# A down projection turned to hidden-by-token layout, with gates applied on GpSimd through DRAM-broadcast rows, and a new order of work in two attention stages

## The diff under test

In the first layer, the down projection now has the weights as the stationary operand and 512 tokens as the moving one, so the hidden values come out with the expert features on the partitions: eight products of a sequence (two groups of tokens, four blocks of features), with the bias and relu in one ScalarE instruction each. Four of them stand before the first chunk, one in each of chunks 0 to 3. The transposes of the gated hidden tile (`hg`) and the VectorE bias and gate instructions are gone. The gates are turned as before, one group of their rows is copied to SBUF, written to DRAM, read back broadcast over 64 partitions for each half of the experts into `g_wide`, and GpSimd multiplies the hidden tile of a chunk by it. The up projection of a chunk moves ahead of its output product. The two products with the carried state stand together, ahead of the value products. Scores come before values in each chunk, and the transposed output uses the bank of the turned keys. At the end of the first layer the chunks of the normalised activations are turned in pairs for chunks 0 to 5, the first four of them being normalised one chunk earlier. The top-two search stands at the end of the previous sequence's program on VectorE. In the second layer the window values are turned one part after each of the first chunks, always in bank 7, the second low-rank product moves into chunk 0, and the attention bias follows the third shifted score of a chunk.

```diff
+    hidden_t = (qx_flat[:, 8 * P:8 * P + EB // P * 512].rearrange("p (j t) -> p j t", j=EB // P),
+                attn2[:].rearrange("p c d -> p (c d)").rearrange("p (j t) -> p j t", j=EB // P))
+    gate_rows = low_t[32:64, HALF:HALF + S]
...
-    turn_banks = (0, 3, 4, 6, 0, 3, 0, 7)
-    turn_freed = (0, 0, 0, 0, 1, 2, 5, 6)
-    gate_banks = (1, 7)
+    pair_turn_banks = (2, 1, 3)
+    turn_banks = {6: 0, 7: 7}
+    gate_banks = (1, 0)
+    output_banks = (1, 1, 1, 1, 1, 1, 1, 7)
+    up_banks = (2, 2, 2, 2, 2, 2, 2, 5)
...
+                    for g in range(NG):
+                        sp.wait_ge(s["gx_ok"], at("gx_ok", g + 1))
+                        sp.dma_start(gate_dram[g], gate_rows[8:8 + E, g * 512:(g + 1) * 512]).then_inc(s["gw_ok"], 16)
+                        sp.wait_ge(s["gw_ok"], at("gw_ok", 16 * (g + 1)))
+                        if g:
+                            sp.wait_ge(s["hm_ok"], at("hm_ok", 4))
+                        for e in range(2):
+                            rows = gate_dram[g].rearrange("(j e) t -> e j t", e=2)[e]
+                            sp.dma_start(g_wide[e * BN:(e + 1) * BN], rows.partition_broadcast(BN)).then_inc(s["gl_ok"], 16)
...
+                    def hidden_gated(c):
+                        g, cols = c // 4, slice(c % 4 * P, (c % 4 + 1) * P)
+                        pool.wait_ge(s["hr_ok"], at("hr_ok", 4 * (g + 1)))
+                        pool.wait_ge(s["gl_ok"], at("gl_ok", 32 * (g + 1)))
+                        nc.gpsimd.tensor_tensor(hidden_t[g][:, :, cols], hidden_t[g][:, :, cols], g_wide[:, :, cols], ALU.mult)\
+                          .then_inc(s["hm_ok"], 1)
...
+                            hidden_gated(c + 1)
...
+                    def experts_relu(i):
+                        g, j = i // 4, i % 4
+                        act.wait_ge(s["hp_ok"], at("hp_ok", i + 1))
+                        if i == 4:
+                            act.wait_ge(s["gkl_ok"], at("gkl_ok", NC // 2))
+                        nc.scalar.activation(hidden_t[g][:, j, :], bank[5 if g else j][:], ACT.Relu, bias=b_down[:, j:j + 1])\
+                          .then_inc(s["hr_ok"], 1)
+                    experts_relu(0)
+                    experts_relu(1)
+                    first_queries_keys(4)
+                    first_queries_keys(5)
+                    experts_relu(2)
+                    experts_relu(3)
+                    for b in range(NG):
+                        act.wait_ge(s["gtp_ok"], at("gtp_ok", b + 1))
+                        nc.scalar.copy(gate_rows[:, b * 512:(b + 1) * 512], bank[gate_banks[b]][32:64, :]).then_inc(s["gx_ok"], 1)
...
+                        else:
+                            pair_turned(0)
+                            pair_turned(1)
+                        def experts_gate():
+                            act.wait_ge(s["f_ok"], at("f_ok", c + 1))
+                            if c:
+                                act.wait_ge(s["f1_ok"], at("f1_ok", c))
+                            nc.scalar.activation(tanh_f[:], bank[up_banks[c]][:, 0:D], ACT.Tanh, scale=0.25).then_inc(s["tf_ok"], 1)
                         if c + 1 < NC:
+                            experts_gate()
                             decays(c + 1)
...
-                        act.wait_ge(s["hgtp_ok"], at("hgtp_ok", c + 1))
-                        if c:
-                            act.wait_ge(s["f_ok"], at("f_ok", c))
-                        nc.scalar.copy(hgt[:], bank[2][:].rearrange("p (j t) -> p j t", t=P)).then_inc(s["hgt_ok"], 1)
-                        if c == NC - 1:
-                            for b in range(4):
-                                chunk_turned(b)
-                        act.wait_ge(s["f_ok"], at("f_ok", c + 1))
-                        if c:
-                            act.wait_ge(s["f1_ok"], at("f1_ok", c))
-                        nc.scalar.activation(tanh_f[:], bank[5][:, 0:D], ACT.Tanh, scale=0.25).then_inc(s["tf_ok"], 1)
+                        if c < 4:
+                            experts_relu(4 + c)
+                        if c + 1 == NC:
+                            experts_gate()
...
-                    middle_state(0)
-                    for c in range(NC):
-                        dve.wait_ge(s["tg_ok"], at("tg_ok", c + 1))
+                    def decayed_values(c):
+                        dve.wait_ge(s["vg_ok"], at("vg_ok", c + 1))
                         dve.wait_ge(s["din_ok"], at("din_ok", c + 1))
                         if c:
                             dve.wait_ge(s["ds_ok"], at("ds_ok", c))
...
                             vt[:, :, 0:4:3, :], bank[0][:, 0:D].rearrange("p (j e d) -> p j e d", e=2, d=DH),
                             decay_in[:, c % 2, :].rearrange("p (j e d) -> p j e d", e=2, d=DH), ALU.mult)\
                           .then_inc(s["vt_ok"], 1)
+                    def output_gate(c):
+                        dve.wait_ge(s["tg_ok"], at("tg_ok", c + 1))
                         if c >= 2:
                             dve.wait_ge(s["y_ok"], at("y_ok", c - 1))
                         nc.vector.scalar_tensor_tensor(silu_g[:, c % 2, :], tanh_g[:], 1.0, bank[0][:, D:2 * D],
                                                        ALU.add, ALU.mult).then_inc(s["sg_ok"], 1)
-                        for j in range(4):
+                    def experts_gate(c):
+                        dve.wait_ge(s["tf_ok"], at("tf_ok", c + 1))
+                        nc.vector.scalar_tensor_tensor(f_gates[:, c % 2, :], tanh_f[:], 1.0, bank[up_banks[c]][:, 0:D],
+                                                       ALU.add, ALU.mult).then_inc(s["f1_ok"], 1)
+                    middle_state(0)
+                    for c in range(NC):
+                        for j in range(3):
                             causal_scores(c, j)
+                        dve.wait_ge(s["tg_ok"], at("tg_ok", c + 1))
+                        decayed_values(c)
+                        causal_scores(c, 3)
+                        output_gate(c)
                         if c:
                             gated_output(c - 1)
-                        dve.wait_ge(s["hp_ok"], at("hp_ok", c + 1))
-                        if c:
-                            dve.wait_ge(s["hg_ok"], at("hg_ok", c))
-                        nc.vector.tensor_add(hb[:], bank[2][:], bc_down[:]).then_inc(s["hb_ok"], 1)
-                        dve.wait_ge(s["hb_ok"], at("hb_ok", c + 1))
-                        if c:
-                            dve.wait_ge(s["hgtp_ok"], at("hgtp_ok", c))
-                        nc.vector.scalar_tensor_tensor(
-                            hg[:].rearrange("p (e b) -> p e b", e=E), hb[:].rearrange("p (e b) -> p e b", e=E), 0.0,
-                            g_all[:, c, :].unsqueeze(2).broadcast_to([P, E, BN]), ALU.max, ALU.mult)\
-                          .then_inc(s["hg_ok"], 1)
+                        if c + 1 < NC:
+                            experts_gate(c)
+                        if c == NC - 2:
+                            dve.wait_ge(s["rs2"], at("rs2", 1))
+                            for b in range(4):
+                                normalise2(b)
                         if c + 1 < NC:
                             dve.wait_ge(s["ds_ok"], at("ds_ok", c + 1))
...
                               .then_inc(s["state_ok"], 1)
                         else:
-                            dve.wait_ge(s["rs2"], at("rs2", 1))
-                            for b in range(NC - 2):
+                            dve.wait_ge(s["rs2"], at("rs2", 2))
+                            for b in range(4, NC - 2):
                                 normalise2(b)
-                        if c:
-                            finish_chunk(c - 1)
                         dve.wait_ge(s["otok_ok"], at("otok_ok", c + 1))
                         dve.wait_ge(s["dout_ok"], at("dout_ok", c + 1))
                         if c:
...
                         nc.vector.bn_stats(o_stats[:], o_tok[:]).then_inc(s["ost_ok"], 1)
                         dve.wait_ge(s["ost_ok"], at("ost_ok", 2 * c + 1))
                         nc.vector.bn_aggr(o_mom[:], o_stats[:]).then_inc(s["ost_ok"], 1)
-                        dve.wait_ge(s["tf_ok"], at("tf_ok", c + 1))
-                        nc.vector.scalar_tensor_tensor(f_gate[:], tanh_f[:], 1.0, bank[5][:, 0:D], ALU.add, ALU.mult)\
-                          .then_inc(s["f1_ok"], 1)
-                        if c == NC - 1:
-                            dve.wait_ge(s["rs2"], at("rs2", 2))
+                        if c:
+                            finish_chunk(c - 1)
+                        if c + 1 < NC:
+                            middle_state(c + 1)
+                        else:
+                            experts_gate(c)
+                        normalise_output(c)
+                        if c + 1 == NC:
+                            dve.wait_ge(s["rs2"], at("rs2", 3))
                             normalise2(NC - 2)
-                        else:
```

(149 more changed lines are left out.)

164 lines of the change are left out of this document (91 added, 73 removed).

## The program it belongs to

```python
def layer0_attn(x, Wq, Wk, Wv, Wg, Wgk1, Wgk2, bgk2, gamma, beta, Wout):
    gk = log_sigmoid(x @ Wgk1 @ Wgk2 + bgk2) / 16.0        # q, k, v, gk: 16 heads of 16
    def step(state, inp):
        state = state * exp(gt)[..., None] + vt[..., None] * kt[..., None, :]
        return state, einsum('bhvk,bhk->bhv', state, qt)
    out = layernorm(scan(step)) * gamma + beta
    return (out * silu(x @ Wg)) @ Wout

def layer0_ffn(x, w_gate, Wd, bd, Wu, bu):                 # 8 experts, bottleneck 64, top 2
    gates = softmax of the two largest of x @ w_gate, 0 for the other experts
    h = relu(einsum('td,edb->teb', x, Wd) + bd)
    y = 0.5 * (einsum('teb,ebd->ted', h, Wu) + bu)
    return einsum('te,ted->td', gates, y)

def layer1_attn(x, ...):   # 16 query heads, 2 key heads, window of 64 keys around the query
    return softmax(q @ k_win) @ v_win @ Wo + bo

def layer1_ffn(x, ...):    # ternary weights, relu squared, plus a low-rank path
    ...

x = x + layer0_attn(layernorm(x)) * silu(layer0_ffn(layernorm(x)))
x = x + layer1_attn(layernorm(x)) * silu(layer1_ffn(layernorm(x)))
```

## Baseline

| what | value |
|---|---|
| time, median of 3 (lowest to highest) | 3802.44 us (3802.12 to 3804.59) |
| profiled execution, its own time | 3803.47 us |
| its span in the trace | 3801.7 us |
| TensorE matmul busy | 3562.5 us (94%), 35,196 instructions |
| VectorE busy | 2682.4 us (71%) |
| ScalarE busy | 1898.2 us (50%) |
| GpSimd busy | 1084.9 us (29%) |
| granted TensorE clock | 0.9 or more of full speed in every slice |
| DMA | 63.37 MB, 17 GB/s on average |

### One profiled run, no edit

How to read it: one execution, slowest core, us unless ns; L and a number is a source line. 1 busy time by engine, 2 the same in 40 slices (tenths; PEclk the granted TensorE clock), 3 DMA queues, 4 the chain that set the end, 5 groups by cost and what they waited for, 6 DMA issues and landing times.

```text
span 3801.7 us, 90111 instructions
## 1 busy us (share of the span) xinstructions
PE 3562.5 (94%) x35196; PEld 2363.2 (62%) x35196; DVE 2682.4 (71%) x6255; ACT 1898.2 (50%) x4311; POOL 1084.9 (29%) x1329
## 2 busy tenths in 40 slices
PE   3999999999999999999989999999999999999999
PEld 2666666666666666666656666666666566666666
DVE  4767677677767767677666776767767777676767
ACT  2264462645536365363643736446264553635536
POOL 3323233232322313223222232323323232231322
PEclk9999999999999999999999999999999999999999
DMA  3000010000100000000000100001000010000000
GB/s 87 1 13 23 2 35 1 14 22 2 34 1 18 18 13 23 2 28 8 13 24 1 31 5 13 23 2 35 1 14 22 2 34 1 17 19 13 23 2 24
DMA packets 72718, 63.37 MB, mean 17 GB/s; under 512 B 18032, under 2 KB 71904, under 8 KB 72288
## 3 DMA queue, kind: packets, MB, share of 16 engines
q1 hardware_dynamic: 72288, 57.52, 5.0%
HBM read 40.72 MB, written 16.78 MB: 15 GB/s over the span
## 4 chain that ended last, share of the span: by engine, by line
PE 19%; issue 14%; POOL 7%; DVE 5%; ACT 5%; POOLq 0%; ACTq 0%; DVEq 0%
PE bank L1587 2%; PE bank L1682 2%; PE bank L1545 2%; PE bank L1699 2%; PE bank L1601 2%; ACT am L933 1%; POOL qx L719 1%; POOL o_rstd L732 1%; POOL o_gam L735 1%; PE bank L1629 1%; DVE am L1141 1%; POOL o_bet L739 1%; POOL end_mask L770 1%; PE bank L386 1%; PE bank L1363 1%
## 5 line engine op out<-in xcount | busy, mean ns | idle before, releaser
L791 POOL TENSOR_TENSOR qx<-qx 128x512 f32<-128x512 f32 x256 | 278.4, 1092 | 677.8 <-ACT qx L1009 676.9
L1329 DVE TENSOR_TENSOR sq_lo<-qx,sq_hi 128x512 fp32r<-128x512 f32 x256 | 208.1, 813 | 198.6 <-ACT sq_hi L988 198.1
L1141 DVE TENSOR_TENSOR am<-bank,causal 128x512 f32<-128x512 f32 x512 | 316.9, 680 | 17.3 <-PE bank L1443 17.3
L1253 DVE TENSOR_REDUCE row_max<-bank 128x4 f32<-128x384 f32 x512 | 270.6, 549 | 79.4 <-PE bank L1587 74.5
L728 POOL TENSOR_SCALAR o_veps<-o_mom 128x1 f32<-128x1 f32 x128 | 28.6, 223 | 881.3 <-DVE o_mom L1211 879.0
L1363 PE MATMUL bank<-w_down,xt 128*128 128x512 f32 x512 | 252.2, 615 | 0.0
L1520 PE MATMUL bank<-w_up,hgt 128*128 128x256 f32 x1024 | 246.2, 381 | 3.6 <-ACT hgt L883 3.6
L1363 PE MATMUL bank<-w_vg,xt 128*128 128x512 f32 x512 | 240.8, 593 | 0.0
L1699 PE MATMUL bank<-sq_hi,pj_t 128*128 128x512 f32 x512 | 214.9, 420 | 16.3 <-DVE sq_lo L1329 9.7
L1260 DVE TENSOR_TENSOR am<-bank,row_max 128x384 f32<-128x384 f32 x384 | 213.9, 557 | 13.2
L830 ACT ACTIVATE decay_in<-bank 128x256 f32<-128x256 f32 x128 | 49.2, 384 | 340.1 <-PE bank L1396 339.9
(11 more groups left out here) (252 smaller groups left out, 8958.0 us busy)
## 6 DMA issues: line engine op xcount, KB each, us to landing
qt<-in_L_attn_x SPq DMA_DIRECT2D x136, 128.0 KB, 2.2
x<-in_L_attn_x SPq DMA_DIRECT2D x128, 128.0 KB, 2.3
out<-x SPq DMA_DIRECT2D x128, 128.0 KB, 1.7
x<-in_L_ffn_w_fc SPq DMA_DIRECT2D x1, 1024.0 KB, 5.5
attn<-in_L_ffn_w_proj SPq DMA_DIRECT2D x1, 1024.0 KB, 7.8
w_up<-in_L_ffn_Wu SPq DMA_DIRECT2D x1, 512.0 KB, 5.9
w_down<-in_L_ffn_Wd SPq DMA_DIRECT2D x2, 256.0 KB, 3.5
w_vg<-in_L_attn_Wv SPq DMA_DIRECT2D x1, 256.0 KB, 4.5
```

What stands on the lines that cost most here:

```text
L791: nc.gpsimd.tensor_tensor(sq[:, n % 3, :], relu[:, n % 3, :], relu[:, n % 3, :], ALU.mult)\
L1141: nc.vector.tensor_tensor(am_tiles[:, :, j], bank[3 + j][:].rearrange("p (f e t) -> p f e t", f=2, e=2), causal[:].unsqueeze(1).unsqueeze( ...
L1253: nc.vector.tensor_reduce(row_max[:, j, :], scored, AX.X, ALU.max, negate=(j == 0))\
L1329: nc.vector.tensor_tensor(sq_lo[:, n % 3, :], sq[:, n % 3, :], sq_hi[:, n % 3, :].bitcast(F32), ALU.subtract)\
```

## Timing with the edit

The edit saved 2.3% of the run time.

| what | before | after |
|---|---|---|
| time, median (lowest to highest) | 3802.81 us (3802.12 to 3804.59) | 3715.9 us (3712.91 to 3720.18) |
| ratio after to before | | 0.9771 (0.9759 to 0.9783) |
| span of the profiled execution | 3801.7 us | 3711.4 us |
| TensorE busy, instructions | 3562.5 us, 35,196 | 3420.2 us, 34,684 |
| VectorE busy | 2682.4 us | 2515.5 us |

The changed kernel is 86.9 us faster, 5.4 us a sequence. The forecast was 131 us by its sum, 132 us by its time (3,670 us, range 3,590 to 3,765).

A forecast was written before the change was run, and what follows sets the result against it. TensorE was taken to bound the first attention's chunks; 7.7 + 2.5 + 1 - 3 = 8.2 us a sequence, 131 us over 16 sequences, gave 3,670 us, with a range of 3,590 to 3,765 us.

The forecast's parts named there:

- TensorE bounds the chunk, VectorE and GpSimd don't: First attention: a chunk takes about 12.45 us, TensorE issuing almost without a break; VectorE has about 9.2 us, GpSimd 4.1 us.
- A chunk loses 1.1 us: First attention: transposes 0.65 us, masked-score wait about 0.4, grouped state products 0.1; some 1.1 us a chunk, 7.7 over seven.
- Waits at the end of the first layer and in the second attention give 2 to 3 us: Waits of 1.05 and 1.27 us around the last chunk, 0.93 at second-attention value turns, get other work: 2 to 3 us.
- The gates' way through DRAM costs 3 us a sequence: Chunk 0's up projection waits for gates about 10 us; TensorE has some 7 us of other work: 3 us stall a sequence.
- The down projection moved into the opening fills 1 us of idle time: Opening of a sequence: the down projection moved there fills about 1 us of idle time.

## Looking back

### Why the prediction was right in direction and its gain half too large

The change makes the kernel 86.9 us faster (3802.81 to 3715.9 us), where 131 us were forecast, because TensorE's queue set the length of a chunk in the first attention and the change makes that queue shorter: chunks 1 to 3 (of 0 to 7) took 12.48 us each and take 10.83, though they still hold one down projection. Over six chunks of a sequence that is 9.1 us. About 2.5 us of it are lost again in the other stages, and some 15 us of the whole in the clock and at the start of the two loop turns.

- **TensorE bounds the chunk, VectorE and GpSimd don't: right in the middle, not at the end.** Two VectorE sums of 512 elements were added in each chunk, in place of the 1.37 us of bias and gate instructions that are gone; they took more, 2.37 us in chunks 1, 2, 4 and 6 and 3.2 us in chunk 5. Chunks 1 to 4 kept their 10.83 and 9.18 us to the hundredth; chunks 5 and 6 grew by 1.44 and 1.96 us, and the whole kernel took 3802.93 us. The late chunks lost their down projection and came near to VectorE's own time, and the last one waits 2.28 us for masked scores in the changed kernel.
- **A chunk loses 1.1 us: too small, it was 1.64 us.** The forecast had 0.65 us for the transposes, 0.4 us for a wait and 0.1 us for the state products in one group. Putting the products apart again cost 0.33 us a chunk (and with the slow clock in the last chunk 46.7 us in all), three times the forecast term: two more changes between products of 128 columns of weights and those of 32 cost queue time. Putting four transposes back cost 0.44 us a chunk and 56.8 us in all. What is left of 1.64 us, 0.87 us, is for the most part waits: 0.31 us ahead of the output products, 0.11 us inside their first pair, 0.2 us at the transposes, which the forecast had counted as their work, and 0.18 us between the state update and the output projection, each read from the timelines and not tried by itself. So 0.77 of the 1.64 us is shown by runs, and for the rest the cause stays open between the new order of work and the VectorE instructions that are gone. The Trainium skill, TensorEngine Tiling (Array Packing), Key Properties, says that a change of tiling mode drains the engine; the trace agrees, with 1.88 us against 1.55 us for the same state and value products in two groups and in one.
- **Waits at the end of the first layer and in the second attention give 2 to 3 us: wrong, this is the step that failed.** They were seen as gaps that other work fills. But the work moved to them was less than the work moved away (no scores, cumulating products or down projection stand there any more), and the engines that end them, VectorE with the masked scores, GpSimd with the reciprocal roots, became no earlier. The waits of 1.05, 0.46 and 1.27 us became 2.28, 1.33 and 0.82 us. The change also put four normalisations, 2.00 us on VectorE, ahead of the masked scores of the last chunk. In the second attention the 0.93 us became 0.92 us for another tile; that part of the change alone took 3806.49 us against 3803.7 us. From the last values to the end of the second attention the kernel now takes 0.74 us a sequence more than before, with the same work counted, where 2 to 3 us less were forecast.
- **The search for the top two was not in the sum, and costs 1.2 us a sequence.** It stands on VectorE ahead of the last feed-forward gates, and TensorE's last transposes wait for these 0.24 and 0.81 us. Moved behind them, the last stage fell from 54.67 to 53.47 us.
- **The gates' way through DRAM costs 3 us a sequence: right in kind, 2.25 us in size.** The two broadcasts, 1,024 KB together, took 6.66 us, where the forecast had the 5.5 us of one plain load of 1,024 KB; the write before them took 1.46 us instead of 2.2. With the rows of the first four chunks loaded from elsewhere, chunk 0 fell from 12.77 to 10.52 us and the kernel to 3675.34 us.
- **The down projection moved into the opening fills 1 us of idle time: about that much was filled, but not there.** From the first keys to the first values (the opening) took 12.89 us, with the added and moved work (four down projections, 1.72 us each, and one chunk's scores, 1.07 us) 20.84, and it took 21.34: nothing was filled, as a wait of 0.75 us went and one of 1.12 us for the keys came. With the gates of the first four chunks loaded from elsewhere, chunk 0 took 10.52 us instead of the 12.71 before the change. The transposes and the grouped state products are 0.77 us of these 2.19; the largest part of the rest is the wait of 1.08 us ahead of the cumulating products, where the up projection now stands. Over both stages some 0.9 us of idle time is filled, so the size is near the forecast by luck.
- **The clock was not in the forecast.** Before, it was granted in full in every sequence but for the start and the turn of the loop. After, 4 of the first 15 sequences, and the sixteenth too, took 11.9 to 12.0 us in the last chunk instead of 10.4.

Forecast a sequence: 7.7 + 2.5 + 1 - 3 = 8.2 us. Measured by the stages: 9.1 us in chunks 1 to 6, minus 0.56 us in opening and chunk 0, minus 0.56 us from the last values to the first scores, minus 0.18 and minus 1.18 us, so 6.6 us, 105 us over the kernel. Five slow last chunks of some 1.5 us each, and the first sequence of each of the two loop turns, which lost some 3 us more than before, bring it near the 90 us by which the span became shorter. That the total stayed within the range owes something to luck: the chunks gave 1.4 us more than their term, and this made up for a part of what the waits and the top-two search took. That the slow first sequences come from the loop turn and the clock is read from the trace, not tried.

### What to carry to other kernels

Where one engine's queue is dense, price work from start to next start, and subtract the wait that stands inside such a stretch; a group of small products costs also by how often it makes the engine change its shape, so put like shapes together. When work is moved away from a wait, ask what then fills it: a gap ends with its releaser, and less work ahead of it makes it longer. After a saving, look for the next engine in the chunks that lost most work, for that is where the gain stops. Read the time of an added instruction from the trace of the run that has it: the sums of 0.68 us took up to 1.77 us beside GpSimd.

### What the runs showed of the hardware

- A wait of some 2 us is enough, at times, for TensorE to come back at half its clock, 1.2 instead of 2.4 GHz. Behind one and the same wait the last chunk took 10.4 or 12.0 us, in some sequences the one, in others the other: with a wait of 2.26 to 2.28 us 4 of 15 were slow in the changed kernel and 11 of 15 with the top-two search moved; with one of 1.87 to 1.90 us 9 of 15 with four transposes added, with one of 1.93 to 1.95 us 13 of 15 with the state products apart. So the length of the wait alone doesn't decide it. In the slow case the granted clock was 0.52 over 3 us and the value products took 1.94 us instead of 1.08. The Trainium skill, TensorE: Matmul & The Clock Gate, HAM oscillation, describes such a wait that throttles the engine again at each turn of a loop; these traces agree in kind, and differ in that it comes in some turns only. A saving elsewhere can so be lost in a stage that it didn't touch: with the top-two search moved, 18 us saved in the last stage left 3 us, within the scatter of the two kernels.
- This is also what scatters the changed kernel's times, 3712.91 to 3720.18 us, against 3802.12 to 3804.59 us before; that the scatter comes from the number of slow last chunks is likely from the 1.5 us each, but no trace of a slower execution was taken.
- A VectorE sum of 512 elements from two tiles took 0.68 to 0.69 us with GpSimd idle (128 of 128) and 1.75 to 1.78 us beside GpSimd's product with the gates (80 of 80).
- One product on GpSimd of 512 elements took 1.37 us with the broadcast gates against 1.09 us for the parity products of the same size.
